# First norm's rstd moved behind the projection, value remainders gathered on VectorE, a new order on every engine

### What does this kernel compute?

```python
h = jnp.maximum(_layernorm(x, axis=-1), 0.0)     # (x - m) / jnp.sqrt(v + eps)
...
h = jnp.einsum('bnd,dhf->bnhf', x, W)            # here x is the h above
e_src = jnp.einsum('bnhf,hf->bhn', h, a_src)
e_dst = jnp.einsum('bnhf,hf->bhn', h, a_dst)
e = e_dst[:, :, :, None] + e_src[:, :, None, :]
e = jax.nn.leaky_relu(e, NEG_SLOPE)
mask = (adj > 0.5)[:, None, :, :]
e = jnp.where(mask, e, MASK_VAL)
attn = jax.nn.softmax(e, axis=-1)
out = jnp.einsum('bhij,bjhf->bihf', attn, h)
out = out.reshape(b, n, HEADS * F) + bias
```

### What does the change do?

- `z0` is now `max(x - mean, 0)`, without rstd; the ReLU on ScalarE becomes a copy. rstd multiplies the scores as they are read from PSUM (`scores`) and the two weights (`scaled_weights`, a new small VectorE operation per graph).
- ScalarE no longer copies the projected rows to SBUF (`hv`). `hi_values` and `low_values` read them from PSUM, all on VectorE, cut by pairs of tiles where they were cut by pairs of heads. The remainders of both graphs are on VectorE too; before, GpSimd did all of `low_values`, and `hi_values` and `rest_of_values` of graph 1.
- The column sums of the ReLU output came from `accum_out` on ScalarE. Now TensorE forms them (`column_sums_of_h0`, 4 matmuls of one column for each graph, rstd as the moving column), and `mean_rows` follows inside the heads.
- `keep_busy` (6 dummy matmuls) is gone. The start's memsets moved from VectorE to GpSimd. `no_edges` is in two halves. PSUM banks of the heads and destination rows are dealt anew.
- The order changes on every engine; shown are GpSimd's, VectorE's and TensorE's up to the second layer. ScalarE's order and the order behind that change likewise.

```diff
         def sums_of(g, q, a):
-            return bank(g, B_HEADS[q][a])[:, 0:4 * VAL].rearrange("p (b h v) -> p b h v", b=2, h=2)
+            return bank(g, B_HEADS[g][q][a])[:, 0:4 * VAL].rearrange("p (b h v) -> p b h v", b=2, h=2)
+        def projected(g, a):
+            return bank(g, B_PROJ + a)[:, 0:2 * COLS].rearrange("p (b c) -> p b c", b=2)[:, :, 0:F].rearrange(
+                "p b (h f) -> p b h f", h=HEADS)
...
         B_H0T, B_PROJ, B_TOP = 0, 1, 3
-        B_HEADS = ((1, 2), (0, 3))
+        B_HEADS = (((1, 2), (0, 3)), ((0, 3), (1, 2)))
         B_H1T, B_AH, B_ATH, B_SUMS = 0, 1, 2, 3
         B_REL = (0, 2, 0, 2)
         dst_ps_of = ((bank(0, 0), bank(0, 3), bank(0, 0), bank(far, 0)),
-                     (bank(far, 1), bank(far, 2), bank(far, 0), bank(far, 3)))
+                     (bank(far, 3), bank(far, 0), bank(far, 1), bank(far, 2)))
+        mean_ps = bank(far, B_PROJ + 1)
...
             constants()
             deviation(0, 0, 0)
             deviation(0, 0, 1)
+            paddings()
             deviation(0, 1, 0)
             deviation(0, 1, 1)
-            laplace_weights()
-            low_values(0, 0)
+            own_blocks(0)
+            add_bias(0)
             edge_parts(0)
-            low_values(0, 1)
+            rows_without_edges(0, 0)
             edge_parts(1)
-            add_bias(0)
-            hi_values(1, 0)
-            low_values(1, 0)
-            rest_of_values(1, 0)
-            edge_parts(2)
-            hi_values(1, 1)
-            low_values(1, 1)
-            edge_parts(3)
-            rest_of_values(1, 1)
-            rows_without_edges(0, 0)
             rows_without_edges(0, 1)
             deviation(1, 0, 0)
             deviation(1, 0, 1)
+            edge_parts(2)
+            edge_parts(3)
             degree_sums(0)
             add_bias(1)
             rows_without_edges(1, 0)
             rows_without_edges(1, 1)
+            degree_sums(1)
             deviation(1, 1, 0)
             bias_with_edges()
+            deviation(1, 1, 1)
             degrees(0)
-            deviation(1, 1, 1)
-            own_blocks(0)
+            node_scales(0)
...
             def h0_transposed(g):
                 act.wait_ge(h0t_ps, nth(g, HALVES, HALVES))
-                A.activation(h0t[g][:], bank(g, B_H0T), ACT.Relu, accum_out=h0_sum[g][:, 0:1]).then_inc(h0t_sb, 1)
-            def projected(g):
-                act.wait_ge(proj_ps, nth(g, 2, 2))
-                act.wait_ge(sd_ok, nth(g))
-                A.copy(hv[g][:].rearrange("p (a b) f -> p a b f", a=2),
-                       banks(g, B_PROJ, 2)[:, :, 0:2 * COLS].rearrange("p a (b c) -> p a b c", b=2)[:, :, :, 0:F])
-                A.mul(mean[g][:], bank(g, B_PROJ + 1)[:, 2 * COLS:2 * COLS + F], 1.0 / N).then_inc(hv_ok, 1)
+                A.copy(h0t[g][:], bank(g, B_H0T)).then_inc(h0t_sb, 1)
+            def column_sums_of_h0():
+                act.wait_ge(h0_sum_ps, 1)
+                A.copy(h0_sum[:], mean_ps[:, GRAPHS * F:GRAPHS * F + GRAPHS]).then_inc(h0_sum_sb, 1)
+            def mean_rows():
+                act.wait_ge(mean_row_ps, 1)
+                A.mul(mean[:], mean_ps[:, 0:GRAPHS * F].rearrange("p (g f) -> p g f", g=GRAPHS), 1.0 / N).then_inc(mean_ok, 1)
...
-            def constants():
-                V.memset(c_rows[:], 0.0)
-                V.memset(shift_c[:], SHIFT)
-                for g in range(GRAPHS):
-                    V.memset(sum_cols[g][:, :, SUM_ROWS + PARTS:P], 0.0)
-                    last = V.memset(sum_cols[g][:, :, SUM_ROWS:SUM_ROWS + PARTS], 1.0)
-                last.then_inc(s_const, 1)
...
-            def apply0(g, h):
-                dve.wait_ge(pow_ok[0], nth(2 * g + h))
+            def center0(g, h):
+                dve.wait_ge(mv_ok[0], nth(2 * g + h))
                 for t in tiles_of(h):
-                    last = V.tensor_scalar(z0[g][:, t, :], x_in[g][:, t, :], mv[0][g][:, t, 0:1], rstd[0][g][:, t:t + 1],
-                                           ALU.subtract, ALU.mult)
+                    last = V.tensor_scalar(z0[g][:, t, :], x_in[g][:, t, :], mv[0][g][:, t, 0:1], 0.0, ALU.subtract, ALU.max)
                 last.then_inc(z0_ok[g], 1)
...
             def scores(g):
-                dve.wait_ge(proj_ps, nth(g, 2, 2))
+                dve.wait_ge(proj_ps, nth(g))
+                dve.wait_ge(pow_ok[0], nth(g, HALVES, HALVES))
                 proj = banks(g, B_PROJ, 2)[:, :, 0:2 * COLS].rearrange("p a (b c) -> p a b c", b=2)
-                V.tensor_copy(sd[g][:].rearrange("p k h (a b) -> p a b (k h)", a=2), proj[:, :, :, F:COLS]).then_inc(sd_ok, 1)
+                V.tensor_tensor(sd[g][:].rearrange("p k h (a b) -> p a b (k h)", a=2), proj[:, :, :, F:COLS],
+                                rstd[0][g][:].rearrange("p (a b) -> p a b", a=2).unsqueeze(3).broadcast_to([P, 2, 2, 2 * HEADS]),
+                                ALU.mult).then_inc(sd_ok, 1)
...
-            def hi_values(g, q):
-                hs, cut = slice(2 * q, 2 * q + 2), slice(2 * q * HF, (2 * q + 2) * HF)
+            def scaled_weights(g):
                 dve.wait_ge(b_ok, nth(g))
-                dve.wait_ge(hv_ok, nth(g))
-                V.tensor_tensor(val[g][:, :, hs, 0:HF], hv[g][:, :, cut].rearrange("p t (h f) -> p t h f", h=2),
-                                val[g][:, :, hs, HF:GRP].broadcast_to([P, T, 2, HF]), ALU.mult).then_inc(hi_val_ok[g], 1)
-            def rest_of_values(g, q):
-                hs = slice(2 * q, 2 * q + 2)
-                dve.wait_ge(hi_val_ok[g], q + 1)
-                dve.wait_ge(low_val_ok, nth(g, q + 1, 2))
-                V.tensor_tensor(rest[g][:, :, hs, :], val[g][:, :, hs, :], parts[g][0][:, :, hs, :], ALU.subtract
+                V.tensor_tensor(wr[g][:], val[g][:].rearrange("p t h (a v) -> p t h a v", a=2)[:, :, :, :, HF],
+                                rstd[0][g][:].unsqueeze(2).unsqueeze(3).broadcast_to([P, T, HEADS, 2]), ALU.mult).then_inc(wr_ok, 1)
+            def hi_values(g, a):
+                dve.wait_ge(wr_ok, nth(g))
+                V.tensor_tensor(val[g][:, cut_of(a), :, 0:HF], projected(g, a),
+                                wr[g][:, cut_of(a), :, 0:1].broadcast_to([P, HALF, HEADS, HF]), ALU.mult).then_inc(hi_val_ok[g], 1)
+            def low_values(g, a):
+                dve.wait_ge(wr_ok, nth(g))
+                V.tensor_tensor(val[g][:, cut_of(a), :, GRP:GRP + HF], projected(g, a),
+                                wr[g][:, cut_of(a), :, 1:2].broadcast_to([P, HALF, HEADS, HF]), ALU.mult).then_inc(low_val_ok, 1)
+            def rest_of_values(g, a):
+                cut = cut_of(a)
+                dve.wait_ge(hi_val_ok[g], a + 1)
+                dve.wait_ge(low_val_ok, nth(g, a + 1, 2))
+                V.tensor_tensor(rest[g][:, cut, :, :], val[g][:, cut, :, :], parts[g][0][:, cut, :, :], ALU.subtract
                                 ).then_inc(rest_ok[g], 1)
-            def last_of_values(g, q):
-                hs = slice(2 * q, 2 * q + 2)
-                dve.wait_ge(rest_ok[g], q + 1)
-                V.tensor_tensor(part_lo[g][:, :, hs, :], rest[g][:, :, hs, :], parts[g][1][:, :, hs, :], ALU.subtract
+            def last_of_values(g, a):
+                cut = cut_of(a)
+                dve.wait_ge(rest_ok[g], a + 1)
+                V.tensor_tensor(part_lo[g][:, cut, :, :], rest[g][:, cut, :, :], parts[g][1][:, cut, :, :], ALU.subtract
                                 ).then_inc(lo_ok, 1)
...
             stats(0, 0, 0)
+            stats(0, 0, 1)
             aggregate(0, 0, 0)
+            aggregate(0, 0, 1)
+            center0(0, 0)
+            center0(0, 1)
             variance(0, 0, 0)
-            stats(0, 0, 1)
-            aggregate(0, 0, 1)
             variance(0, 0, 1)
-            apply0(0, 0)
-            apply0(0, 1)
             stats(0, 1, 0)
             stats(0, 1, 1)
+            edge_weights()
             aggregate(0, 1, 0)
+            scores(0)
             aggregate(0, 1, 1)
+            low_scores(0)
+            center0(1, 0)
+            center0(1, 1)
+            top_score(0)
             variance(0, 1, 0)
-            edge_weights()
+            relative(0)
+            edge_sums()
             variance(0, 1, 1)
-            constants()
-            apply0(1, 0)
-            scores(0)
-            apply0(1, 1)
-            low_scores(0)
-            edge_sums()
+            low_relative(0)
+            scaled_weights(0)
             edge_marks(0)
-            top_score(0)
-            relative(0)
+            hi_values(0, 0)
+            low_values(0, 0)
             scores(1)
-            hi_values(0, 0)
-            hi_values(0, 1)
             rest_of_values(0, 0)
             low_scores(1)
+            hi_values(0, 1)
+            low_values(0, 1)
+            last_of_values(0, 0)
+            rest_of_values(0, 1)
             norm_rows()
-            last_of_values(0, 0)
+            last_of_values(0, 1)
             head(0, 0)
             top_score(1)
```

(146 more changed lines are left out.)

155 lines of the change are left out of this document (66 added, 89 removed).

### Where does the old version spend its time?

One profiled execution on the slowest core, in us unless ns is written; L12 is line 12 of the kernel. 1 busy time (PEld: TensorE's weight loads), 2 busy tenths in 40 slices (PEclk: granted clock), 3 DMA queues, 4 the chain that ended last, 5 costly groups with the idle time before them and its releaser, 6 DMA issues.

```text
span 100.9 us, 2634 instructions; the slowest of 8 cores (97.5 to 100.9 us)
## 1 busy us (share of the span) xinstructions
PE 88.8 (88%) x956; PEld 69.1 (68%) x956; DVE 78.8 (78%) x256; ACT 50.8 (50%) x128; POOL 61.3 (61%) x110
## 2 busy tenths in 40 slices
PE   2929999179999999999969999999999989999940
PEld 1214887079999999954346645566779979689940
DVE  0579298999989899996697990049999998994881
ACT  3103089929979999984192115200103314364990
POOL 4145505805997570789397989996950701989630
PEclk9997699995999999999999999999999999999999
DMA  1989979980200000000000000000000000000033
GB/s 37 180 280 280 332 220 373 340 306 28 104 6 12 4 8 0 6 3 0 0 0 0 0 0 0 6 0 3 0 0 0 0 6 0 0 0 0 0 104 104
DMA packets 2952, 6.92 MB, mean 69 GB/s; under 512 B 502, under 2 KB 1917, under 8 KB 2429
## 3 DMA queue, kind: packets, MB, share of 16 engines
q1 hardware_dynamic: 2653, 6.51, 20.2%
q10 hardware_dynamic: 288, 0.27, 1.3%
HBM read 6.24 MB, written 0.53 MB: 67 GB/s over the span
## 4 chain that ended last, share of the span: by engine, by line
PE 77%; DVE 8%; DMA 6%; ACT 4%; issue 2%; ACTq 0%; DVEq 0%
PE ps L1305 13%; PE ps L1389 7%; PE ps L1293 7%; PE ps L1337 7%; PE ps L1344 7%; DMA heads_sb<-in_heads 6%; PE ps L1414 5%; PE ps L1364 5%; PE ps L1361 4%; PE ps L1403 4%; PE ps L1362 3%; DVE rest L908 3%; PE ps L1246 2%; PE ps L1380 2%; PE ps L1277 2%
## 5 line engine op out<-in xcount | busy, mean ns | idle before, releaser
L357 POOL TENSOR_TENSOR rstd<-ve,half_neg 128x2 f32<-128x2 f32 x16 | 11.5, 729 | 15.5 <-DVE ve L850 15.4
L657 ACT ACTIVATE side<-ps,sd 128x512 fp8e4<-128x512 f32 x32 | 19.1, 710 | 2.3 <-DVE late L922 2.3
L979 DVE TENSOR_REDUCE hv<-ps 128x128 f32<-128x896 f32 x8 | 8.4, 1081 | 7.0 <-PE ps L1365 7.0
L1305 PE MATMUL ps<-val,late 128*128 128x66 bf16 x128 | 13.2, 196 | 0.0
L1305 PE MATMUL ps<-rest,late 128*128 128x66 bf16 x128 | 13.1, 197 | 0.0
L1305 PE MATMUL ps<-part_lo,late 128*128 128x66 bf16 x128 | 13.1, 196 | 0.0
L1305 PEld LDWEIGHTS ps<-val,late 128*128 128x128 fp8e4 x128 | 12.4, 99 | 0.0
L1305 PEld LDWEIGHTS ps<-rest,late 128*128 128x128 fp8e4 x128 | 12.3, 99 | 0.0
L1305 PEld LDWEIGHTS ps<-part_lo,late 128*128 128x128 fp8e4 x128 | 12.4, 99 | 0.0
L922 DVE SCALAR_TENSOR_TENSOR late<-side,edge 128x512 uint32<-128x512 uint32 x8 | 7.4, 929 | 0.1
L1293 PE MATMUL ps<-part_lo,edge 128*128 128x66 bf16 x64 | 7.4, 204 | 0.0
(11 more groups left out here) (162 smaller groups left out, 257.0 us busy)
## 6 DMA issues: line engine op xcount, KB each, us to landing
adj_tr<-in_adj_t SPq DMA_DIRECT2D x2, 1024.0 KB, 10.2
adj_in<-in_adj SPq DMA_DIRECT2D x2, 1024.0 KB, 15.5
w_sb<-in_w_nodes SPq DMA_DIRECT2D x1, 448.0 KB, 16.9
out_y<-late SPq DMA_DIRECT2D x3, 128.0 KB, 1.8
x_in<-in_x SPq DMA_DIRECT2D x1, 256.0 KB, 5.9
b_sb<-in_b SPq DMA_DIRECT2D x1, 256.0 KB, 16.8
w_norm<-norm_dram SPq DMA_DIRECT2D x1, 256.0 KB, 4.2
last_sb<-in_last_in SPq DMA_DIRECT2D x1, 193.0 KB, 8.6
```

Of the source, the lines that this page charges most:

```text
L357: G.tensor_tensor(rstd[n][g][:, cut], ve[n][g][:, cut], half_neg[:, cut], ALU.pow).then_inc(pow_ok[n], 1)
L657: last = A.activation(side[n % 2][:, t, :].rearrange("p (t n) -> p t n", t=T), scores, ACT.Sign, bias=sd[g][:, 0, h, t:t + 1], scale=-1.0, ...
L979: V.tensor_reduce(best[g][:, k, :], banks(g, B_REL[k], 2).rearrange("p a n -> p (a n)")[:, 0:RELS * F] .rearrange("p (r f) -> p f r", f=F) ...
L1305: last = mm(bank(g, B_HEADS[q][i // 2])[:, o:o + VAL], pos[g][h][:, t, i * P:(i + 1) * P], parts[g][n][:, t, h, :], start=False, stop=(i % ...
```

### How fast was the old version?

| what | value |
|---|---|
| median of 3 runs | 103.74 us (103.3 to 104.35) |
| the profiled execution's own time | 102.95 us |
| its span, slowest core (core 2) | 100.9 us |
| spans of the 8 cores | 97.5 to 100.9 us |
| PE busy | 88.8 us (88%) |
| DVE busy | 78.8 us (78%) |
| POOL busy | 61.3 us (61%) |
| ACT busy | 50.8 us (50%) |
| PE share of the chain that ended last | 77% |

### What was predicted before the run?

From about 22 us it took TensorE's matmul work to bound the kernel, plus the first no-edges product's start, set by VectorE. Terms -2.2 + 1.6 - 0.5 give -1.1 us, some 0.4 us more from less contention: 102.2 us, range 100.3 to 104.2.

### Did it help?

New time over old: 1.0305, so slower.

The changed kernel took 106.39 us (median of 4 runs, 105.94 to 106.9) against 103.67 us before (the three readings above and one more): 1.0305 times as long, 95% interval 1.022 to 1.039. It is slower. Read once more beside later experiments it took 105.47 us (103.25 to 106.08); over all eight readings the median is 106.0 us. The profiled execution took 105.94 us, its slowest core 103.3 us (before 100.9).

A forecast was written before the change was run, and what follows sets the result against it.

The forecast's parts named there:

- the heads would start 2.2 us earlier: Start of the heads: a shorter VectorE chain lets the first no-edges product start about 2.2 us earlier.
- TensorE's wait of 2.8 us: Ahead of the first no-edges product: TensorE waits 2.8 us for VectorE, which sets when that product can start.
- The remainder of 2.98 us: VectorE ahead of the heads: one remainder taking 2.98 us would take 0.70 us, gaining up to 2.3 us.
- The terms named: VectorE's chain before the heads: up to 2.3 us and 1.3 us gained, two low products and a second remainder paid.
- the second remainder: VectorE before the heads: one more remainder to be paid before all no-edges work is free; remainders take 0.70 us.
- a low product: VectorE before the heads: each of two low products costs about 0.6 us, the size of the high ones.
- VectorE's new work would stay under TensorE's: Heads: value work VectorE takes over from GpSimd stays hidden under TensorE's work, as contention falls too.
- The matmuls in the dense part: TensorE's dense part: 16 column-sum passes add 1.2 us (at most 1.8) and mean rows 0.4 us, together 1.6 us.
- Less contention: Heads: less contention between engines saves some 0.4 us more.
- The half of the 1.0 us gap: TensorE ahead of the first relation: moved transposes may fill half of the 1.0 us gap, saving 0.5 us.
- The other side: Heads: VectorE, nearly full, gets some 4 us more work and TensorE waits, about 105.2 us; chance of slower 0.15.

### Why was the prediction wrong?

Some names first. The "first edge tile" is the first of the eight tiles that VectorE makes for the heads; "h1" is graph 0's input of layer 2, the last thing VectorE makes in this stretch; the "first product" is the first matmul of layer 2, which needs h1. The "sums" are the column sums and mean rows, 20 passes on TensorE that the change put among the heads. The median of the cores is taken over the 8 cores of one profiled execution.

- **That the heads would start 2.2 us earlier.** This step failed. It took TensorE's wait of 2.8 us for a wait for the values. The row names `norm_sb`, a small copy behind the long remainder in VectorE's list, and 1.06 us of transposes stood between that wait and the first no-edges product. The remainder of 2.98 us was there on five of eight cores only. The terms named add up to 2.4 us without the second remainder and to 1.7 us with it, not to 2.2. The remainder did shrink, to 0.70 us on the slowest core, and a low product cost 0.4 us where 0.6 was forecast. TensorE's first no-edges product came 1.0 us earlier in the median (19.6 to 18.6 us), about as much as the transposes that now stand behind it. But VectorE's first edge tile, with which the stage of the heads begins for VectorE and ScalarE, came 1.2 us later after the score matmul (12.8 to 14.0 us). It now stands behind all values and remainders of graph 0, and in front of these VectorE waits 1.7 us for graph 1's projection. The projection came 6.6 us after graph 0's where it had come 3.4 us after it.
- **What the late projection is owed to.** Some 2 us of the 6.6 go with slow TensorE passes. On two cores each projection took 1.19 us and the second came 4.4 us after the first; on six it came after 5.8 to 7.4 us. Of these six core 0 shows a granted clock of 0.67 and 0.65 from 8 to 18 us (1 is 2.4 GHz and 0.5 is 1.2 GHz, so mostly 1.2). The slowest core shows 1.00 there, but its two projections took 2.18 and 1.84 us. Whether the missing dummy matmuls are the reason is not shown: with them back the projection came after 4.5 us in the median, but after 4.4 us when the unaltered changed kernel was profiled again. With the dummy matmuls and the old order of the start together it came after 3.1 us, the first edge tile only 0.4 us earlier, and the kernel took 105.1 us against 106.0 (105.5 in the later reading), so this is the smaller part of the loss.
- **That VectorE's new work would stay under TensorE's, as contention falls too.** This step failed as well. From the first edge tile to h1 VectorE took 21.25 us before and 22.3 us after, on the cores without other waits; TensorE ended its heads after 22.0 us, so VectorE's path was the longer of two almost equal ones. The forecast was right that falling contention would pay for the new work: VectorE was busy for 20.4 us both times. It left out the waits. In the new order VectorE stands idle 1.14 us for ScalarE's side tile, where it had waited 0.5 us for TensorE before, and small gaps make the rest. With the sums left out TensorE ended its heads 1.7 us earlier, and the kernel still took 106.4 us: TensorE waited up to 2.0 us for h1, and on two cores the granted clock then fell to half for a while, 1.7 us more.
- **The matmuls in the dense part.** Forecast 1.6 us, measured 2.2 us (1.68 and 0.53). The 1.2 us for the column sums stood on no row; the bound of 1.8 us beside it was nearly reached. Added to the kernel before they cost 2.1 us; in the changed one taking them away won nothing. Transposes that had stood ahead of the first no-edges product moved behind it, 0.7 us on the slowest cores, and were not counted. What kept TensorE's list from growing by all of this is the clock. Before, the clock was down to half around the end of the 2.8 us wait on all five cores that had it, and 48 no-edges passes took 2.35 us on the slowest; after, the clock stayed at full in the heads, and 48 of them took 1.54 to 1.84 us.
- **Less contention.** It came: on the slowest cores an edge tile took 929 ns in the mean before and 745 ns after, graph 1's edge marks 2.08 us and 1.21 us. The Trainium skill, "SBUF — State Buffer", section "Who interferes with whom", says that a VectorE instruction with two SBUF inputs contends with a GpSimd instruction that reads SBUF; the edge tiles and the remainder, which read two tiles each, agree with that. The gain was used up by VectorE's own new instructions, 60 where it had 54.
- **The half of the 1.0 us gap ahead of the first relation.** 0.8 us of it went, but from the first product to the end nothing was won, 55.8 and 55.9 us. Half of the 0.8 us is taken back by graph 0's transposes (0.47 us before), which now stand behind the first product and not ahead of it; the rest was not traced.
- **The other side.** The sentence on it named the place, VectorE filling up until TensorE waits, at 105.2 us; it was given 15% and should have had more. Its reason, some 4 us of added work, is not what was found: VectorE's busy time in the heads did not grow.

The main cause of the slower kernel is the stretch from TensorE's first no-edges product to the first product of layer 2. On the slowest cores it grew by 3.5 us (21.46 to 24.96), against a start 1.2 us earlier (21.90 to 20.68 us), and that is all but 0.1 of the 2.4 us by which the span grew. In it stand the sums with 2.2 us, waits with 1.7 (1.6 of them one wait that no engine released), more transposes with 0.7, and 1.1 us less for the other matmuls. The sums are not the cause alone, since VectorE's path beside them, 22.3 us from the first edge tile, is as long. The runs show this: relieved of the sums alone the kernel took 106.43 us; relieved of two VectorE remainders alone 105.70; relieved of both 103.14, where the kernel before took 103.10. The last figure is of a kernel that leaves out the sums and has a stretch 0.6 us shorter than before the change, so it shows that both paths have to be shortened, not that each part of the loss is explained.

Two things are open. In the median of the cores the loss is 1.8 us, of which 1.2 lie ahead of the first edge tile and 0.65 behind it, but the start varies by as much between executions. And the waits of TensorE that no engine released cost time where it has no room: four of eight cores had 1.0 to 2.8 us of them inside the heads, and these four are the ones on which the stretch from first edge tile to first product was longer than 22.3 us. That they are waits for instructions held up behind the loads is likely: they moved with the loads, and where a 16 KB block of instructions was moved TensorE went on 1.2 to 1.7 us after it had landed. Taking them away altogether was not tried.

### What carries over to other kernels?

Where two engines run lists of nearly equal length side by side, taking work off one can show nothing, as it did here for each of the two; measure the distance from a common mark to the end of each list, not only the waits of the one that is busy. Moving work to an engine with little idle time needs a sum over its whole list to the next point where others wait for it, and that sum has to hold the waits which the new order makes: here the work stayed at 20.4 us and the path grew by 1.0 us. In an in-order list, one early wait for the second half of the data (here graph 1's scores) delays all of the first half behind it; moving it back brought the first edge tile 0.6 us earlier here, but no time, since that path was not the only one. A wait row names the instruction that waits; look at what stands between it and the work you mean before you count the wait as won.

### What did the runs show of the hardware?

- A TensorE that no engine holds up can stop, most likely for its own instructions. Each core's profile has seven transfers of 16 KB in an instruction queue. In eleven traces of this kernel and its variants TensorE had 38 waits of 0.9 to 3.2 us without a releaser that ended 1.2 to 1.7 us after such a transfer had landed. On the five cores looked at they stood just behind loads of 295 to 387 GB/s (in the wait itself 46 to 138 GB/s were moved), and when loads were moved from about 22 to 28 us to 37 to 42 us, the waits were found there. The Trainium skill, "Runtime: NRT & Kernel Launch", section "Instruction fetch mechanics", has engines refill their instructions in 16 KB blocks through a DMA queue of their own and calls the cost mostly hidden. Here, if these waits are that cost, it was not, and the measurement decides.
- A one-column fp32 pass costs almost as much as a full one: 105 ns against 112 ns.
- After 2.0 us of idle TensorE at the end of the heads (the run without the sums), the granted clock fell to half and cost 1.7 us more on two of the four cores with so long a wait. With 0.9 to 1.0 us of idle time there (sums and two remainders taken away) it fell on none. In the kernel before, an idle time of 2.8 us ahead of the heads brought half clock on all five cores that had it, from 0.6 us before its end to 1.5 us behind it.
- The granted clock of a stretch early in the span can read 1.00 while the matmuls run slower: on the changed kernel's slowest core it reads 1.00 from 8 to 18 us, and eight projection passes took 2.18 and 1.84 us, where they took 1.19 us on other cores.
